# Four float attentions whose scores are formed a second time with keys on partitions, in an eight-core chain of attentions

## The chip, the cores and the metric

One Trainium2 chip, all 8 of its cores. There are 16 sequences; each core has two of them and all of the weights, and there is no traffic between cores. The metric is the device time in microseconds of the slowest core, as a median over runs; lower is better.

## The reference, cut to what matters

Four blocks in a row work on `x` (16 x 128 x 256, 16 heads of 16 features) and a context of the same shape. In the kernel they are eight passes, numbered by `t`:

- t = 0: a float attention over the normed context, with a mask over keys; rms norm behind it.
- t = 1: a float attention over the raw context, with a mask that is also multiplied into the exponentials, and 1e-9 added to their sum; layer norm behind it.
- t = 2, 3: attentions over int8-rounded q, k, v and rounded weights (the quantised ones).
- t = 4: a gated feed-forward.
- t = 5: a float attention over the context, no mask.
- t = 6: a float self-attention with a mask over pairs of query and key.
- t = 7: a feed-forward.

```python
scores = jnp.einsum('bhqd,bhkd->bhqk', q, k) * scale
scores = jnp.where(mask[None, None], -jnp.inf, scores)      # t = 6
attn = jax.nn.softmax(scores, axis=-1)
out = jnp.einsum('bhqk,bhkd->bhqd', attn, v)
# t = 1:
m = jnp.max(scores, axis=-1, keepdims=True)
e = jnp.exp(scores - m) * mask
probs = e / (jnp.sum(e, axis=-1, keepdims=True) + 1e-09)
```

## The kernel before

Each of the two sequences of a core (b = 0, 1) is a tile of 128 tokens and has four PSUM banks of 512 float columns. The 16 heads of an attention lie in four chunks of four heads; chunk c is bank c, 128 queries on partitions by 4 x 128 keys. Chunk r is also a strip of 32 partitions of `qT` and `k_heads`: the score products contract over 32 rows (`k_heads` holds two heads' features in a strip, each with the other's rows zeroed), so that four strips of the array work side by side.

The steps of a float attention, by their names in the order: `mask` (biases into the banks, products with `ident_b` or `strip_row`), `score` (L734: q stationary, keys moving, 256 columns), `max` (VectorE, L1165, one reduction for each bank, negated), `clamp` (L1176, for masked ones), `exp` (ScalarE, L938: one exponential for each head, since the bias is the head's own maximum of each query), `flip` (TensorE, L749: each head's 128x128 weights turned so that keys lie on partitions), `first` or `evac` (copy out of PSUM: ScalarE L945 in t = 0, 5, 6; VectorE L1218 in t = 1, with the mask's weight), `values` (L768 or L764: 32 output features by 128 queries, four column strips side by side), and the sums: in t = 0, 5, 6 VectorE adds `prob` up (`total`, L1225), inverts (`inv_denom`, L1247), GpSimd spreads it (`spread`, L1368), TensorE turns it (`spin`, L779), ScalarE keeps it (`spin_keep`, L950), and VectorE multiplies (`settle`, L1254). In t = 1 the sums ride in a column of `v_float`, and the result is turned back and forth (`lift`, `back`, `share`, `attend`, `att_keep`). Then `out` (L801) and `sum`.

What sets the order of the work: every engine's program is one list, `SCHEDULE`, written out by hand in the file (an entry is the sequence, the step, its chunk or half). Each engine runs through it in order and picks its own steps; a step waits on semaphores and all behind it on that engine wait with it. The two sequences alternate in it. Some entries are there for the clock alone: `rest`, `churn` (L843), products of `stirred` whose result is not used. Weights come by DMA from the start on, in the order of the passes.

```python
if a.quantised:
    last = act.activation(prob[b][:, h, :], src, ACT.Exp, bias=bias, scale=d_score[:, i:i + 1], accum_out=sums[b][:, h:h + 1])
else:
    last = act.activation(prob[b][:, h, :], src, ACT.Exp, bias=bias)
```

Of the kernel before, what the change touches and what calls it, by code (L numbers as in the profile page):

```python
# [13 lines left out]
P = 128  # L14
BATCHES, S, D, H = 16, 128, 256, 16
B = BATCHES // CORES
DH = D // H
# [14 lines left out]
SUMS = DH  # L32
# [34 lines left out]
class Attention:  # L67


    def __init__(self, index, weights, kv, pre_g, pre_b, bq=None, bk=None, bv=None, bias=None,  # L70
# [11 lines left out]
        self.guard = {"batch": (1e-30, ALU.max), "weights": (1e-9, ALU.add)}.get(mask)  # L82

        self.weighted = mask == "weights"
        self.summed = not self.quantised and not self.weighted

    def taken_by_act(self, c):
        return self.summed
# [64 lines left out]
def softmax_and_values(p):  # L153

    if p.quantised:
# [3 lines left out]
    stages = ("mask1 mask3 mask0 mask2 score0 score1 max0 clamp0 exp0 max1 clamp1 exp1 flip0 max2 clamp2 evac0 exp2 "  # L159
              "flip1 max3 clamp3 values0 evac1 exp3 flip2 values1 evac2 flip3 values2 evac3 values3").split()  # L160
    left_out = {None: ["mask0", "mask1", "mask2", "mask3", "clamp0", "clamp1", "clamp2", "clamp3"], "batch": ["mask1", "mask2", "mask3"]}.get(p.mask, [])
    stages = [stage for stage in stages if stage not in left_out]
    if p.summed:
        stages = [stage.replace("evac", "first") for stage in stages]
        for c in range(NC):
            stages.insert(stages.index("exp%d" % c) + 1, "total%d" % c)
    return stages


def round_of_statistics(kind, rms):  # L170
# [4 lines left out]
NUMBERED = ["mask", "score", "max", "clamp", "exp", "invert", "scale", "weigh", "press", "round", "flip", "first", "evac", "values", "q", "q_keep", "q_widen", "k_keep", "gate",  # L175
            "denom", "inv_denom", "lift", "back", "share", "total", "spread", "spin", "spin_keep", "settle", "up", "gelu", "mix", "down"]
# [7 lines left out]
def settling(p):  # L184

    guard = ["denom"] if p.guard else []
    if p.summed:
        return [step + half for half in "01" for step in guard + ["inv_denom", "spread", "spin", "spin_keep", "settle"]]
    return [step + half for half in "01" for step in ["lift", "back"] + guard + ["inv_denom", "share"]] + ["attend", "att_keep"]
# [23 lines left out]
def chain_stages(b):  # L213
    stages = numbered(["ctx_turn"] + round_of_statistics("ctx", True) + ["ctx_keep", "stats_x", "aggr_x", "square_x", "ctx_norm", "norm_turn",
                       "norm_keep", "power_x"], 0)
    stages += keys_and_values(0) + numbered(["clear"] + (["consts", "late_consts"] if b == 0 else ["mask_turn", "mask_keep"]), 0)
# [8 lines left out]
1clear 0clear 0ctx_turn 0stats_ctx 0aggr_ctx 0square_ctx 1restof0 0stats_x 0power_ctx 0norm_keep 0restof0 0aggr_x  # L225
0ctx_norm 0restof0 0square_x 0norm_turn 0power_x 1restof0 0norm 0dve_take 0ctx_keep 0turn 0k 0act_take 0consts 0q0
0k_keep0 1stats_ctx 0v 0q_keep0 1aggr_ctx 0k_keep1 1square_ctx 0q1 0v_keep 1power_ctx 1ctx_turn 1stats_x 0q_keep1
0mask0 1ctx_keep 1ctx_norm 0score0 0late_consts 1norm_keep 1norm_turn 0score1 0max0 1k 1aggr_x 0clamp0 1square_x 0max1
1power_x 1mask_turn 1v 0max2 1mask_keep 0exp0 1norm 1turn 1v_keep 0clamp1 1k_keep0 1act_take 0flip0 0exp1 1dve_take
1k_keep1 1q0 0max3 1q1 0first0 0clamp2 0total0 0flip1 1q_keep0 1q_keep1 0values0 0total1 0exp2 1mask0 1score0 0denom0  # L230
0clamp3 0inv_denom0 0exp3 1score1 0total2 0spread0 0flip2 1max0 0first1 0flip3 0total3 0first2 0values1 1clamp0
# [70 lines left out]

FLOAT = [a.index for a in ATTENTIONS if not a.quantised]
QUANTISED = [a.index for a in ATTENTIONS if a.quantised]
SUMMED = [a.index for a in ATTENTIONS if a.summed]
GUARDED = [a.index for a in ATTENTIONS if a.guard]
CLAMPED = [a.index for a in ATTENTIONS if a.mask or a.quantised]

# [1120 lines left out]
```

## Time and profile before

| | us |
|---|---|
| median of 3 runs, slowest core | 188.83 (186.29 to 189.26) |
| span of the profiled execution, slowest core | 184.4 (the 8 cores: 181.0 to 184.4) |
| median less that span | 4.4 |
| busy in the span: TensorE | 157.9 (86%) |
| VectorE | 135.1 (73%) |
| ScalarE | 116.8 (63%) |
| GpSimd | 39.9 (22%) |

The profiled execution's own time is its span of 184.4 us; what a run has around it (start and end) is in the 188.83 and not in the span. "PE" is TensorE, "PEld" its weight loads, "DVE" VectorE, "ACT" ScalarE. A TensorE that is busy has a product in flight; products overlap, so busy is more than what they would take in a dense stream. PEclk is the share of 2.4 GHz that was granted. In time the passes lie about so: t = 0 from 14 to 34 us, t = 1 from 34 to 56, the quantised ones to 98, the gated feed-forward to 131, t = 5 to 148, t = 6 to 167, the last feed-forward to the end.

### The profile page before, as it was taken

Reading aid. Unit: us, or ns where it says so; the run is one execution under the profiler, and the core shown is the slowest. Engines: PE = TensorE matmul, PEld = TensorE weight load, DVE = VectorE, ACT = ScalarE, POOL = GpSimd, SP = SyncE. Lnnn points to the kernel's source line nnn. Section 1 sums busy time; section 2 is a strip of 40 time slices with the busy share of each in tenths; the row PEclk is TensorE's granted clock in tenths of the full one; section 3 lists DMA queues with packets and bytes.
Section 4 is the critical chain, followed back from the end, with each engine's and each line's share of the span. In section 5 each row is a group of like instructions: output and inputs, shape, how many; then the busy total and the mean of one; then the engine's idle time right before and its main releaser. Section 6 shows DMA issues by size and latency. Waiting matters only on the chain.

```text
span 184.4 us, 3784 instructions; the slowest of 8 cores (181.0 to 184.4 us)
## 1 busy us (share of the span) xinstructions
PE 157.9 (86%) x1319; PEld 116.9 (63%) x1319; DVE 135.1 (73%) x428; ACT 116.8 (63%) x394; POOL 39.9 (22%) x66
## 2 busy tenths in 40 slices
PE   1599999999978736968877998999997999899994
PEld 1185676765636612754546995899665667569893
DVE  5368999689977969789797777664839669993300
ACT  0505898259713899956945991279569429996340
POOL 6211002130023143521602441110141220110400
PEclk9969999999999995597899999999999999999999
DMA  5849651619962429300000000000000000000000
GB/s 103 206 97 302 225 194 48 198 51 293 316 256 79 166 68 338 109 0 4 0 0 2 5 0 0 0 4 2 0 4 0 0 0 5 0 4 0 0 28 28
DMA packets 7306, 14.44 MB, mean 78 GB/s; under 512 B 1016, under 2 KB 5624, under 8 KB 6904
## 3 DMA queue, kind: packets, MB, share of 16 engines
q1 hardware_dynamic: 6704, 13.85, 24.2%
q10 hardware_dynamic: 584, 0.36, 0.9%
q8 instruction: 10, 0.16, 0.3%
q14 instruction: 8, 0.07, 0.1%
HBM read 13.95 MB, written 0.26 MB: 77 GB/s over the span
## 4 chain that ended last, share of the span: by engine, by line
PE 53%; ACT 24%; DVE 15%; issue 3%; DMA 2%; POOL 2%; DVEq 0%
ACT prob L938 9%; PE ps L631 8%; PE ps L818 8%; ACT prob L935 8%; PE ps L801 6%; PE ps L670 5%; PE ps L749 5%; PE ps L734 4%; PE ps L833 4%; PE ps L768 4%; PE ps L684 2%; DVE neg_max_raw L1165 2%; DMA ident<-in_ident 2%; DVE probT L1216 2%; POOL rstd L1340 2%
## 5 line engine op out<-in xcount | busy, mean ns | idle before, releaser
L938 ACT ACTIVATE prob<-ps,neg_max 128x128 f32<-128x128 f32 x128 | 35.0, 412 | 2.5 <-DVE neg_max L1176 1.3
L935 ACT ACTIVATE prob<-ps,neg_max,d_score 128x128 f32<-128x128 f32 x64 | 28.4, 485 | 5.8 <-DVE neg_max L1174 5.7
L1165 DVE TENSOR_REDUCE neg_max_raw<-ps 128x4 f32<-128x512 f32 x40 | 26.3, 680 | 2.1 <-PE ps L734 1.7
L818 PE MATMUL ps<-hT,w 128*128 128x128 f32 x192 | 22.5, 276 | 0.5 <-ACT hT L911 0.5
L818 PEld LDWEIGHTS ps<-hT,w 128*128 128x128 f32 x192 | 22.0, 192 | 1.2 <-ACT hT L911 1.1
L1340 POOL TENSOR_TENSOR rstd<-moments,power 128x1 f32<-128x1 f32 x14 | 7.8, 558 | 59.0 <-DVE moments L1073 59.0
L749 PE MATMUL ps<-ident,prob 128*128 128x128 f32 x128 | 19.1, 281 | 1.3 <-ACT prob L938 1.1
L631 PE MATMUL ps<-hT,weights 128*128 128x128 f32 x128 | 18.3, 289 | 1.4 <-DVE hT L1148 0.9
L631 PEld LDWEIGHTS ps<-hT,weights 128*128 128x128 f32 x128 | 16.3, 197 | 4.1 <-DVE hT L1148 1.6
L749 PEld LDWEIGHTS ps<-ident,prob 128*128 128x128 f32 x128 | 14.0, 141 | 5.6 <-ACT prob L938 3.6
L1361 POOL TENSOR_TENSOR prob<-prob,prob_scale 128x512 f32<-128x512 f32 x12 | 12.6, 1047 | 20.6 <-DVE prob_scale L1189 20.6
L911 ACT ACTIVATE hT<-ps,fvec 128x128 f32<-128x128 f32 x14 | 6.4, 459 | 15.0 <-PE ps L684 15.0
L801 PE MATMUL ps<-weights,attT 128*128 128x256 f32 x48 | 14.8, 437 | 1.0 <-DVE attT L1254 0.7
L1225 DVE TENSOR_REDUCE sums<-prob 128x4 f32<-128x512 f32 x24 | 15.5, 670 | 0.1
L935 ACT ACTIVATION_READ_ACCUMULATOR prob<-ps,neg_max,d_score 128x1 f32 x64 | 14.8, 231 | 0.0
L945 ACT ACTIVATE probT<-ps 128x512 f32<-128x512 f32 x24 | 13.9, 682 | 1.4 <-PE ps L749 1.3
L833 PE MATMUL ps<-w,prob 128*128 128x256 f32 x64 | 14.7, 380 | 0.0
L833 PEld LDWEIGHTS ps<-w,prob 128*128 128x128 f32 x64 | 11.8, 190 | 1.4
L976 ACT ACTIVATE prob<-ps,fvec 128x128 f32<-128x128 f32 x32 | 8.9, 376 | 5.5 <-PE ps L818 5.4
L801 PEld LDWEIGHTS ps<-weights,attT 128*128 128x128 f32 x48 | 9.3, 213 | 4.5 <-DVE attT L1254 1.6
L1355 POOL TENSOR_TENSOR x<-x,rvec 128x256 f32<-128x256 f32 x14 | 10.1, 725 | 9.5 <-PE ps L684 9.5
L734 PE MATMUL ps<-k_heads,qT 32*128 32x256 f32 x128 | 10.1, 406 | 0.0
(134 smaller groups left out, 274.2 us busy)
## 6 DMA issues: line engine op xcount, KB each, us to landing
weights<-in_attention_weights SPq DMA_DIRECT2D x5, 768.0 KB, 9.0
w<-in_L_xattn_ff_w SPq DMA_DIRECT2D x1, 2048.0 KB, 12.4
w<-in_L_xattn_w SPq DMA_DIRECT2D x2, 1024.0 KB, 11.0
rvec<-in_row_constants SPq DMA_DIRECT2D x1, 1664.0 KB, 10.3
weights<-in_attention_weights SPq DMA_DIRECT2D x48, 32.0 KB
w<-in_L_xattn_ff_w SPq DMA_DIRECT2D x1, 1024.0 KB, 17.1
weights<-in_attention_weights SPq DMA_DIRECT2D x2, 256.0 KB, 7.5
prob<-in_ctx SPq DMA_DIRECT2D x2, 128.0 KB, 5.3
```

The costliest lines, as they stand in the source:

```text
L631: last = pe.matmul(dst(mt), weights[:, a.index, which, kt, mt * P:(mt + 1) * P], src[:, kt, :], start=(kt == 0), stop=(kt == KT - 1))
L734: last = pe.matmul(bank(b, r)[:, kt * HC * S:(kt + 1) * HC * S], q[strip, kt, :], k_heads_of(a, b)[strip, kt, :, :], start=(a.mask is None ...
L749: last = pe.transpose(dst[:, j, :], src[:, c * CH + j, :], one[:, :])
L801: last = pe.matmul(y_out(b), attT[b][:, kt, :], weights[:, a.index, 3, kt, :], start=(kt == 0), stop=(kt == KT - 1))
L818: last = pe.matmul(dst[:, j * S:(j + 1) * S], w1[f.index][:, kt, c0:c0 + P], hT[b][:, kt, :], start=(kt == 0), stop=(kt == KT - 1))
L833: last = pe.matmul(down_out(f, b), hidden[b][:, m, :], w2[f.index][:, m, :], start=(m == 0), stop=(m == MT - 1))
L935: last = act.activation(prob[b][:, h, :], src, ACT.Exp, bias=bias, scale=d_score[:, i:i + 1], accum_out=sums[b][:, h:h + 1])
L938: last = act.activation(prob[b][:, h, :], src, ACT.Exp, bias=bias)
L945: act.activation(probT[b][:, heads_slice(c), :], heads_of(chunk_bank(b, c)), ACT.Identity).then_inc(probT_by_act[b], 1)
L1165: dve.tensor_reduce(dst[b][:, hs], heads_of(chunk_bank(b, c)), AX_X, ALU.max, negate=True).then_inc(done[b], 1)
L1225: dve.tensor_reduce(sums[b][:, heads_slice(c)], prob[b][:, heads_slice(c), :], AX_X, ALU.add).then_inc(totalled[b], 1)
L1361: pool.tensor_tensor(prob[b][:, hs, :], prob[b][:, hs, :], prob_scale[b][:, hs].unsqueeze(2).broadcast_to([P, CH, S]), ALU.mult).then_inc( ...
```

## The change

In the four float attentions the exponentials are no longer turned. The first scores (queries on partitions) now serve the maxima alone. `max` writes the negated maxima of a chunk into `nm_wide`, `tip` turns those of two chunks with one 128x128 transpose, and `tip_keep` copies them (with the floor, on VectorE, where there is a mask; else on ScalarE) into `nm_rows`, where a row holds one head's maxima, by query. `lay` then fills two banks again, keys on partitions: for each head one product of 32 rows with `one_hot`, which lays the negated maxima of the head's queries on all 128 key partitions, and one product of 32 rows with the head's keys stationary and the queries moving. In t = 1 and 6 a product with `ident_b` puts the turned mask in first. One exponential for each bank, 128x512, writes `probT`, with no evacuation behind it. `values` is as before, and beside it each chunk has four products with `ones_pairs` that sum `probT` over keys into rows of the shape of the result; VectorE inverts those, 128x128 for a half (`sums_invert`, behind a ScalarE copy with the guard in t = 0 and 1), and `settle` multiplies. In t = 1 the mask's weight is multiplied into `probT` (`ease`), and the turning back and forth is gone. `clamp`, `total`, `spread`, `spin`, `lift`, `back`, `share`, `attend` and `first` are gone. In t = 0 the mask over keys becomes the exponential's bias, one value for a partition (`key_bias`). `SCHEDULE` is written anew from end to end, with 8 entries of `rest` in place of 8 and none of `churn` in place of 6. The quantised attentions and the feed-forwards do the same instructions as before.

```diff
 def settling(p):
-    guard = ["denom"] if p.guard else []
-    if p.summed:
-        return [step + half for half in "01" for step in guard + ["inv_denom", "spread", "spin", "spin_keep", "settle"]]
-    return [step + half for half in "01" for step in ["lift", "back"] + guard + ["inv_denom", "share"]] + ["attend", "att_keep"]
+    return [step + half for half in "01" for step in (["sums_keep"] if p.guard else []) + ["sums_invert", "settle"]]
...
+        one_hot = sb("one_hot", [P, CH, P], F32)
+        ones_pairs = sb("ones_pairs", [P, HC, STRIP], F32)
+        nm_wide = pair(sb, "nm_wide", [P, HALVES, P], F32)
+        nm_rows = pair(sb, "nm_rows", [P, S], F32)
...
+            def tip(t, half, b):
+                a = PASSES[t]
+                pe.wait_ge(nm_found[b], NC * FLOAT.index(a.index) + (half + 1) * NC // HALVES)
+                pe.transpose(nm_out(b, half), nm_wide[b][:, half, :], ident[:, :]).then_inc(nm_tp[b], 1)
+
+            def lay(t, half, b):
+                a = PASSES[t]
+                chunks = range(half * NC // HALVES, (half + 1) * NC // HALVES)
+                pe.wait_ge(nm_kept[b], HALVES * FLOAT.index(a.index) + half + 1)
...
+                if a.mask in ("weights", "pairs"):
...
+                    for r in chunks:
+                        pe.matmul(chunk_bank(b, r), ident_b[:, :], bias[:, :].unsqueeze(1).broadcast_to([P, CH, S]),
+                                  start=True, stop=False, skip_group_check=True)
+                for j in range(CH):
+                    for r in chunks:
+                        strip = slice(r * STRIP, (r + 1) * STRIP)
+                        pe.matmul(chunk_bank(b, r)[:, j * S:(j + 1) * S], one_hot[strip, j, :], nm_rows[b][strip, :],
+                                  start=(j == 0 and a.mask not in ("weights", "pairs")), stop=False, skip_group_check=True)
+                for kt in range(KT):
+                    for m in range(HC):
+                        for r in chunks:
+                            strip = slice(r * STRIP, (r + 1) * STRIP)
+                            j = kt * HC + m
+                            last = pe.matmul(chunk_bank(b, r)[:, j * S:(j + 1) * S], k_heads_of(a, b)[strip, kt, m, :], qT[b][strip, kt, :],
+                                             start=False, stop=True, skip_group_check=True)
...
-                for j in range(CH):
-                    last = pe.transpose(dst[:, j, :], src[:, c * CH + j, :], one[:, :])
...
+                if not a.quantised:
+                    for j in range(CH):
+                        last = pe.matmul(sums_out(b, half)[j * STRIP:(j + 1) * STRIP, :], ones_pairs[:, m, :],
+                                         source[:, c * CH + j, :], start=False, stop=(m == HC - 1), skip_group_check=True)
...
+                if not a.quantised:
+                    act.wait_ge(laid[b], NC * FLOAT.index(a.index) + c + 1)
+                    act.activation(probT[b][:, heads_slice(c), :], heads_of(chunk_bank(b, c)), ACT.Exp,
+                                   bias=key_bias[:, b:b + 1] if a.mask == "batch" else 0.0).then_inc(exp_done[b], 1)
+                    return
...
-                        last = act.activation(prob[b][:, h, :], src, ACT.Exp, bias=bias)
...
-                act.activation(probT[b][:, heads_slice(c), :], heads_of(chunk_bank(b, c)), ACT.Identity).then_inc(probT_by_act[b], 1)
...
+            def ease(t, c, b):
...
+                dve.tensor_tensor(probT[b][:, hs, :], probT[b][:, hs, :], mask_weightT[:, :].unsqueeze(1).broadcast_to([P, CH, S]),
+                                  ALU.mult).then_inc(eased[b], 1)
...
-                dve.tensor_reduce(sums[b][:, heads_slice(c)], prob[b][:, heads_slice(c), :], AX_X, ALU.add).then_inc(totalled[b], 1)
...
+                dve.reciprocal(row_inv[b][:, half, :], src).then_inc(row_inverted[b], 1)
```

## Rows read from the trace of the kernel before

**Rows 1.** The head of the profile page.

```profile
span 184.4 us, 3784 instructions; the slowest of 8 cores (181.0 to 184.4 us)
...
```

**Rows 2.** Stretches: start:end, length, busy us (records) by engine, PEclk, DMA.

```profile
...
14.00:34.00 20.00, 19.12 (x192) 13.58 (x192) 18.22 (x64) 14.81 (x50) 2.27 (x6) 1.00 0.61 193
34.00:56.00 22.00, 20.29 (x190) 12.76 (x189) 18.81 (x56) 12.40 (x44) 3.05 (x5) 1.00 0.66 218
56.00:98.00 42.00, 31.18 (x236) 21.19 (x234) 35.52 (x116) 30.83 (x120) 13.89 (x16) 0.84 0.26 83
...
115.00:131.00 16.00, 16.00 (x124) 14.37 (x125) 10.82 (x28) 10.73 (x30) 1.27 (x2) 1.00 0.01 2
131.00:148.00 17.00, 15.35 (x151) 10.58 (x150) 11.63 (x31) 10.89 (x32) 4.26 (x9) 1.00 0.00 1
148.00:167.00 19.00, 18.11 (x182) 12.24 (x181) 16.33 (x45) 15.30 (x51) 2.95 (x7) 1.00 0.01 2
...
```

**Rows 3.** The chain that ended last: start us, us, what.

```profile
...
22.00 0.86 PE ps L734 x16
...
24.13 0.36 PE ps L768 x8
24.75 0.62 PE ps L768 x16
25.62 0.87 PE ps L670 x4
...
28.33 1.78 PE ps L749 x16
...
36.05 0.86 PE ps L717 x4
...
40.07 3.13 ACT prob L938 x12
...
117.05 1.78 PE ps L631 x16
...
```

**Rows 4.** TensorE groups from 148 to 167 us: records, busy, mean ns.

```profile
...
L749 PE MATMUL ps<-ident,prob 128*128 128x128 f32 x32 | 4.7, 279 | 0.4 <-ACT prob L938 0.4
L631 PE MATMUL ps<-hT,weights 128*128 128x128 f32 x24 | 3.3, 279 | 0.0
L768 PE MATMUL ps<-probT,v_summed 128*32 128x128 f32 x64 | 3.2, 283 | 0.3 <-ACT probT L945 0.2
L734 PE MATMUL ps<-k_heads,qT 32*128 32x256 f32 x32 | 2.6, 413 | 0.0
L717 PE MATMUL ps<-pair_bias,ident_b 128*128 128x512 bf16 x8 | 2.2, 382 | 0.0
L801 PE MATMUL ps<-weights,attT 128*128 128x256 f32 x5 | 1.5, 398 | 0.0
L779 PE MATMUL ps<-ident,inv_wide 128*128 128x128 f32 x4 | 1.3, 322 | 0.2 <-ACT inv_T L950 0.2
L670 PE MATMUL ps<-weights,hT 128*128 128x256 f32 x4 | 1.0, 380 | 0.0
...
```

**Rows 5.** Groups of ScalarE and VectorE, whole run.

```profile
...
L938 ACT ACTIVATE prob<-ps,neg_max 128x128 f32<-128x128 f32 x128 | 35.0, 412 | 2.5 <-DVE neg_max L1176 1.3 <-DVE neg_max L1165 1.1
...
L1225 DVE TENSOR_REDUCE sums<-prob 128x4 f32<-128x512 f32 x24 | 15.5, 670 | 0.1
...
L945 ACT ACTIVATE probT<-ps 128x512 f32<-128x512 f32 x24 | 13.9, 682 | 1.4 <-PE ps L749 1.3
...
L1176 DVE TENSOR_SCALAR neg_max<-neg_max_raw 128x4 f32<-128x4 f32 x24 | 3.7, 159 | 0.0
L950 ACT ACTIVATE inv_T<-ps 128x128 f32<-128x128 f32 x12 | 3.6, 300 | 3.3 <-PE ps L779 3.3
...
L1182 DVE RECIPROCAL inv_sum<-sums 128x4 f32<-128x4 f32 x16 | 2.6, 170 | 3.0 <-ACT prob L935 2.7
...
L1247 DVE RECIPROCAL inv_denom<-sums 128x8 f32<-128x8 f32 x8 | 1.5, 192 | 0.1
...
```

More of the change, by code:

```diff
@@ L80, in __init__ @@
         self.quantised = delta is not None
[L82 to L88, printed above, removed]
+        self.guard = {"batch": 1e-30, "weights": 1e-9}.get(mask)
+        self.floored = mask is not None
 class FeedForward:
@@ L158, in softmax_and_values @@
                 "values1 evac2 round3 flip3 values2 evac3 values3").split()
[L159 to L162, printed above, removed]
-    if p.summed:
[L164 to L167, printed above, removed]
+    ease = " ease%d" if p.mask == "weights" else ""
+    masks = {"batch": "mask0 ", "weights": "mask1 mask3 mask0 mask2 ", "pairs": "mask1 mask3 mask0 mask2 "}.get(p.mask, "")
+    halves = ["lay0 exp0", "exp1", "lay1 exp2", "exp3"]
+    if ease:
+        halves = [half + ease % c for c, half in enumerate(halves)]
+    return (masks + "score0 score1 max0 max1 tip0 max2 tip_keep0 max3 " + halves[0] + " tip1 tip_keep1 " + " ".join(halves[1:])
+            + " values0 values1 values2 values3").split()
 def round_of_statistics(kind, rms):
     return [step + kind for step in ["stats_", "aggr_"] + (["square_"] if rms else []) + ["power_"]]
-NUMBERED = ["mask", "score", "max", "clamp", "exp", "invert", "scale", "weigh", "press", "round", "flip", "first", "evac", "values", "q", "q_keep", "q_widen", "k_keep", "gate",
-            "denom", "inv_denom", "lift", "back", "share", "total", "spread", "spin", "spin_keep", "settle", "up", "gelu", "mix", "down"]
+NUMBERED = ["mask", "score", "max", "clamp", "exp", "invert", "scale", "weigh", "press", "round", "flip", "evac", "values", "q", "q_keep", "q_widen", "k_keep", "gate",
+            "tip", "tip_keep", "lay", "ease", "sums_keep", "sums_invert", "settle", "up", "gelu", "mix", "down"]
 def numbered(names, t):
@@ L304 @@
 QUANTISED = [a.index for a in ATTENTIONS if a.quantised]
-SUMMED = [a.index for a in ATTENTIONS if a.summed]
+CLAMPED = [a.index for a in ATTENTIONS if a.quantised]
 GUARDED = [a.index for a in ATTENTIONS if a.guard]
-CLAMPED = [a.index for a in ATTENTIONS if a.mask or a.quantised]
+EASED = [a.index for a in ATTENTIONS if a.mask == "weights"]
 ROUND_OF_CTX, ROUND_OF_X = 0, 1
@@ L324, in q_products @@
     return KT * a.index + mt + 1
-def taken_before(a, c, by_act):
-    return sum(other.taken_by_act(n) == by_act for other in ATTENTIONS[:a.index + 1] for n in range(NC if other is not a else c))
 def round_before(t):
@@ L789, in attend @@
-            def attend(t, c, b):
-                a = PASSES[t]
-                pe.wait_ge(att_ready[b], HALVES)
-                for kt in range(KT):
-                    last = pe.transpose(turned(b)[:, kt * S:(kt + 1) * S], att[b][:, kt * P:(kt + 1) * P], ident[:, :])
-                last.then_inc(att_tp[b], 1)
+                half, m = c // HC, c % HC
+                source = (probT_q if a.quantised else probT)[b]
+                for j in range(CH):
+                    last = pe.matmul(attT_out(a, b, half)[j * STRIP:(j + 1) * STRIP, :], v_pairs_of(a, b)[:, half, j, m * STRIP:(m + 1) * STRIP],
+                                     source[:, c * CH + j, :], start=(m == 0), stop=(m == HC - 1), skip_group_check=True)
```

379 lines of the change are left out of this document (179 added, 200 removed).

## The prediction, made before the changed kernel was timed

> **What bounds the kernel now.** I read the head of the page first, then the stretches, then the chain, then the groups by line of one stretch. The medians of the runs, 188.83 us, stand 4.4 us above the profiled span of 184.4 [rows 1]; my sum is made in the span, and the 4.4 us go on top. The four float attentions lie in four stretches of 20, 22, 17 and 19 us, 78 together [rows 2]. In them TensorE has something in flight for 19.12, 20.29, 15.35 and 18.11 us, 72.9 in all: the reader is to see that only 5.1 us are quite empty, with the clock at its upper level (1.00). VectorE and ScalarE are busy 16.33 and 15.30 of 19 in the last of them. So three engines are near full, and in the chain the pieces of TensorE alternate with one of ScalarE of 3.13 us, twelve exponentials of single heads [rows 3].
>
> Busy is not dense, though, so the next question is how much of the stretch TensorE needs if nothing makes it wait. The chain has dense pieces: 16 transposes in 1.78 us (0.111 each), 16 records of a 128x128 float product in 1.78 (0.111), 4 of 256 columns in 0.87 (0.218), 16 score records in 0.86 (0.054), 4 mask products of 512 bf16 columns in 0.86 (0.215) [rows 3]. For `values`, 8 records alone take 0.36 and 16 take 0.62, so 8 more cost 0.26, 0.033 each. Two points matter in counting. A float product stands in the trace as two records: the code has 16 score products for two sequences, the stretch has 32 records; it has 32 value products and 64 records. A transpose is one record: 32 and 32 [rows 4]. And four strips share the array: 0.054 is a quarter of the 0.218 that a record of 256 columns takes on the whole array.
>
> The stretch from 148 to 167 us, record by record [rows 3, 4]: 32 x 0.111 = 3.55 transposes, 24 x 0.111 = 2.66, 64 x 0.033 = 2.11 values, 32 x 0.054 = 1.73 scores, 8 x 0.215 = 1.72 masks, 5 x 0.218 = 1.09, 4 x 0.111 = 0.44, 4 x 0.218 = 0.87. That is 14.2; two small groups not shown add about 1. So 15.2 of 19 us, and the room is 3.8 us, a fifth. A fifth of 78 is 15.6 us of room in the float stretches; the ends that I keep are 13 and 20.
>
> **The change, TensorE.** For one sequence in one attention:
> - `lay`, both halves: 16 `one_hot` products and 16 with the keys, 128 columns each, float, so 64 records. A half has only two strips to alternate between. A strip alone takes what the array takes for 128 columns, 0.111 a record; two side by side give 0.0545. 64 x 0.0545 = 3.5 us. No row has two strips, so the bounds: were all four at work it would be 0.027, 1.75 us; were there no overlap 0.111, 7.1 us. I take the middle, as it is nearest to the score row, in which a strip holds its full rate beside others.
> - masks again in t = 1 and 6: 4 x 0.215 = 0.86.
> - sums by ones: 16 products of the shape of `values`, 32 records x 0.033 = 1.06 (0.9 to 1.5, by the piece of 8 in 0.36).
> - two `tip`: 0.22.
> - gone: 16 transposes, 1.78; two `spin`, 0.22; in t = 1 instead of the spins four `back` and two `attend`, 0.67.
>
> Over the eight (four attentions, two sequences): 28.0 + 4 x 0.86 = 3.4, + 8.5, + 1.8, less 14.2, less 6 x 0.22 = 1.3 and 2 x 0.67 = 1.3. The sum is +24.9 us of dense TensorE work. In the stretch of t = 6 alone it is 2 x (3.5 + 0.86 + 1.06 + 0.22 - 1.78 - 0.22) = 7.3 against a room of 3.8: even with no idle left, that stretch is 3.5 us longer. Over all four it is 24.9 - 15.6 = +9.3 (5 to 12 by the ends of the room).
>
> **ScalarE.** Gone are 128 exponentials, 35.0 us busy, 24 copies, 13.9, and 12 copies of inverses, 3.6 [rows 5]. In come 32 exponentials of 128x512; the copy of that shape takes 13.9 / 24 = 0.58, so 18.6; and 4 + 8 small copies of at most 0.3, 3.6. That is about -30 us, and none of it comes straight off the time: it lies beside a TensorE that needs longer. What it is worth is the idle time of TensorE that it ends, which is in the room already.
>
> **VectorE.** Gone are 24 additions, 15.5 us, 24 clamps, 3.7, and the small inversions, 1.5 and as much again [rows 5]. In come 12 floored copies, 3.6 at the 0.3 of ScalarE's copies of inverses, and 16 inversions of 128x128. An inversion of 4 columns takes 0.170 and one of 8 takes 0.192 [rows 5], 5.5 ns more for each column; 128 columns make 0.170 + 124 x 0.0055 = 0.85 us, and all 16 make 13.6. Bounds: 0.3, as that copy of 128x128, and 3.1, if all of the 0.192 went by columns (0.024 each), which the small step from 4 to 8 columns speaks against. So VectorE is relieved by some 6 us net and stays at 14 or so of the longer stretch of t = 6; it is not the bound. The Trainium skill ("VectorE: DVE Perf Modes", First, the fixed hardware budget) says that the reciprocal is an iterative divide with a repeat count of 8, which as an estimate is 8 cycles of 0.96 GHz a column, 1.07 us for 128. By it VectorE's sum would be 3.5 us more, at no change of the total.
>
> The inversion is now on the path: the sums come out with the last `values`, and then follow inversion 0.85 and `settle` before `out`, where before the inverse was mostly ready. Behind that inversion on VectorE's list wait the other sequence's `max` and statistics. Cover for it is the other sequence's `lay`, 1.75 a half, which the new order puts between; without the cover it costs 8 x 1.1 = 9 us.
>
> The path has a second new piece: `max` of two chunks, `tip` 0.33, copy 0.3, before the first `lay` can start. Beside it stand the other sequence's keys, queries and values products.
>
> **Elsewhere.** Six warm products leave a stretch where TensorE is busy 31.18 of 42 us; removing them gives nothing, and the clock there averages 0.84 already [rows 2]. It may fall for longer, or, since TensorE comes out of t = 1 with more to do, shorter: -1 to +3. The first microseconds get a few more constants (`one_hot`, 128x512): 0 to 0.5.
>
> **What idle is left.** The stretch from 115 to 131 shows 16.00 busy of 16.00, so this order can be dense where TensorE has work of the other sequence at hand [rows 2]. In the float ones each pass end still has sum, statistics, power and norm in a row, and TensorE waits behind the last exponential of each attention. No idle at all is the best case, and 15.6, all of it as now, the worst. I take about 1 us a stretch, 4.1, nearer the best, as ScalarE's queue has become short: 24.9 - 15.6 + 4.1 = 13.4. The span is then 184.4 + 13.4 = 197.8, the time 202.2, rounded to 202.
>
> **The rivals.**
> 1. *The idle stays.* The chain of each sequence (maxima, tip, copy, lay, exponential, values, inversion, settle, norm) is as long as the old one, and two sequences don't fill it. Then the whole 24.9 us come on top: 184.4 + 24.9 + 4.4 = 213.7, say 209 to 214. For it: two new links, and in-order queues. Against: ScalarE's 3.13 us pieces leave the path [rows 3].
> 2. *No overlap of two strips.* `lay` takes 7.1 us in place of 3.5: 28 more, 230. Against: the score rows.
> 3. *Faster: ScalarE and VectorE were the bound and the lay products are cheap.* The mechanism is `lay`: if its records ran at 0.027, it would add 14 us in place of 28, and the total 10.9, less than the room of 15.6. With no idle left the time is 188.8 - 4.7 = 184.1, and 186 with 2 us of it. The sign turns where the 512 `lay` records of the four attentions cost 28.0 - 9.3 = 18.7 us, 0.0365 each. For it: two stretches show ScalarE and VectorE over 80% busy. Against: it needs a strip to pass 128 columns in half of what the array takes, and no row has that.
> 4. *Same.* The room is 20 and not 15.6, so +4.9, no idle remains, and the new order also gains in the quantised stretch, of whose 42 us VectorE leaves 6.5 free [rows 2]; with 0 to 5 of these the time is 189 to 194.
>
> **How the numbers follow.** Chances: forecast (197 to 207) 0.58; rival 1 0.19; rival 2 0.05; rival 3 0.06; rival 4, which with a little idle reaches to 196, 0.12, two thirds of it within 2%. Of rival 3, 0.05 is faster by over 2%. A change of 2% is 3.8 us, about what a measurement of this kernel can tell from none: faster below 185.1, slower above 192.6. Faster 0.05, same 0.09, slower 0.86. The range reaches from within rival 4, 192, to rival 1 but for its tail, 213; some 0.2 is left out.
>
> **What would show it.** In the changed kernel the four stretches grow by 2 to 5 us each, with TensorE over 95% busy and its dense sum over 88%; a `lay` half of t = 5 takes 1.75 to 2.0 us with two records starting per 0.11; ScalarE falls under 90 us; 16 inversions near 0.85 us; the chain through the float stretches is TensorE nearly alone. The forecast is wrong if `lay` records come at under 0.04 us, if TensorE stands empty for more than 8 us in the four stretches, or if the quantised stretch moves by more than 3 us.

## The result, and the profile after

The changed kernel took 220.0 us (median of 4 runs, 216.97 to 223.6); in the same session the kernel before took 188.2, so the ratio is 1.164, with a 95% interval of 1.157 to 1.171. That is some 31 us more, slower as forecast, and outside the range of 192 to 213. The profiled execution's slowest core has a span of 215.1 us, against 184.4 before [rows 1]. (In some executions of any of these kernels one die's cores run at a lower clock than the other's and take longer; the ratios leave these out, and as the profiles shown below of the one-exponential, four-strip and no-maxima kernels come from such executions, nothing rests on their spans.)

The head of the profile page after, the engines' busy times, and the chain's shares by engine:

```profile
span 215.1 us, 4908 instructions; the slowest of 8 cores (208.3 to 215.1 us)
...
PE 183.6 (85%) x1964; PEld 147.5 (69%) x1964; DVE 141.1 (66%) x396; ACT 86.0 (40%) x266; POOL 38.3 (18%) x54
...
PE 61%; DVE 26%; ACT 5%; issue 3%; POOL 2%; DMA 1%; SPq 0%; DVEq 0%
```

Where are the 31 us? A milestone that both traces have is the second sequence's sum at the end of each pass. From one to the next (t = 0 counted from 14 us), the four float attentions grew by 6.1 (t = 0), 7.2 (t = 1), 7.9 (t = 5) and 6.0 us (t = 6): 79.9 before, 107.1 after. The stretch t = 2 to 4 went from 75.8 to 77.2, the last feed-forward from 12.5 to 14.3. So the float attentions have 27.2 of the 30.7 us of span. The last feed-forward's 1.8 us stand on every core, though it does the same instructions; no run explains them.

The stretches of after that answer to [rows 2], in the same columns (start:end, length, busy of PE, PEld, DVE, ACT, POOL, clock, DMA share, GB/s):

```profile
14.00:40.00 26.00, 24.99 (x366) 21.14 (x366) 18.02 (x55) 8.95 (x21) 1.27 (x2) 1.00 0.59 176
40.00:69.00 29.00, 25.63 (x345) 18.52 (x344) 21.94 (x48) 7.99 (x18) 3.10 (x5) 0.99 0.64 189
69.00:112.00 43.00, 30.45 (x228) 22.07 (x227) 37.68 (x116) 30.90 (x122) 14.13 (x15) 0.78 0.15 50
...
146.00:171.00 25.00, 22.99 (x304) 19.15 (x304) 12.11 (x25) 7.87 (x16) 1.79 (x3) 0.80 0.01 1
171.00:198.00 27.00, 25.45 (x356) 19.89 (x356) 16.44 (x37) 8.01 (x15) 2.52 (x4) 1.00 0.01 2
```

ScalarE is down to a third of each float stretch. TensorE is empty for 7.9 us in the four (5.1 before), and in t = 5 its granted clock averages 0.80, where before it was 1.00. VectorE, which was to be relieved, is busy for 141.1 us against 135.1 before, and its share of the chain rose from 15% to 26%.

The chain from 40 to 69 us (t = 1; start us, us, what):

```profile
45.31 0.11 PE ps L748
...
46.15 1.08 PE ps L733 x16
47.22 0.26 PE ps L748
47.48 0.43 PE ps L762 x2
47.91 1.09 PE ps L767 x16
49.00 0.89 PE ps L774 x16
...
60.25 1.09 PE ps L767 x16
61.34 0.94 PE ps L774 x16
62.28 0.59 ACT probT L944
...
62.90 0.52 DVE probT L1200
...
65.28 0.89 DVE row_inv L1258 x2
```

`lay` (L767 `one_hot`, L774 keys) stands in the chain whole, 1.98 us a half, and the pass ends through one exponential, the mask's weight, and two inversions in a row. At the second sequence's end, from 62 us on, TensorE has only that sequence's values and sums and two unused products, and then stands idle for 2.55 us, up to 67.44. The elapsed time for all four passes: from the second sequence's first score to its `out` took 11.1, 13.9, 10.8 and 12.5 us before and takes 14.8, 21.6, 17.4 and 15.7 after, 21.2 more in all, of which 4.4 in t = 5 are the clock, as the cores below show.

The groups of after that answer to [rows 4, 5]:

```profile
L944 ACT ACTIVATE probT<-ps 128x512 f32<-128x512 f32 x24 | 13.0, 595 | 28.4 <-PE ps L774 28.4
...
L767 PE MATMUL ps<-nm_rows,one_hot 32*128 32x128 f32 x256 | 20.4, 302 | 0.5 <-DVE nm_rows L1193 0.5
...
L774 PE MATMUL ps<-qT,k_heads 32*128 32x128 f32 x256 | 18.6, 288 | 0.0
L813 PE MATMUL ps<-weights,attT 128*128 128x256 f32 x48 | 15.1, 442 | 4.0 <-DVE attT L1247 3.4
...
L800 PE MATMUL ps<-probT,v_summed 128*32 128x128 f32 x256 | 14.1, 295 | 0.0
L804 PE MATMUL ps<-probT,ones_pairs 128*32 128x128 f32 x256 | 14.0, 286 | 0.8 <-issue 0.8
...
L1258 DVE RECIPROCAL row_inv<-ps 128x128 f32<-128x128 f32 x8 | 7.6, 955 | 4.9 <-PE ps L804 4.8
L1258 DVE RECIPROCAL row_inv<-row_sums 128x128 f32<-128x128 f32 x8 | 7.3, 936 | 1.3 <-ACT row_sums L959 1.3
```

And the chain of the slowest core in t = 5, where the clock falls:

```profile
152.22 0.97 DVE row_inv L1258
...
153.57 1.20 DVE nm_wide L1178 x2
154.76 0.88 DVE row_inv L1258
...
155.94 1.29 DVE nm_wide L1178 x2
157.23 0.04 issue
157.28 0.41 PE ps L748
157.69 2.01 PE ps L767 x16
```

For five microseconds VectorE's list is the chain: inversion, maxima of the other sequence, inversion, maxima. Then the 16 `one_hot` records take 2.01 us in place of 1.09. Two windows on core 3, the slowest:

```profile
154.00:158.00 4.00, 2.42 (x20) 1.33 (x10) 3.83 (x8) 0.54 (x2) 0.00 (x0) 0.92 0.00 0
158.00:166.00 8.00, 8.00 (x94) 7.35 (x96) 1.54 (x4) 2.52 (x5) 1.24 (x2) 0.50 0.01 2
```

Core 2 (208.3 us) reaches the same place of its program 2.4 us earlier, so its windows for the same work are these:

```profile
151.60:155.60 4.00, 2.42 (x26) 1.41 (x16) 3.83 (x8) 0.54 (x2) 0.00 (x0) 1.00 0.00 0
155.60:163.60 8.00, 7.20 (x136) 6.18 (x133) 4.37 (x10) 2.52 (x5) 1.24 (x2) 1.00 0.01 2
```

On core 3 the clock at its lower level (0.50) follows a TensorE that was busy 2.42 of 4 us and waited twice, 0.59 and 0.93 us. Core 2 was busy the same 2.42 of 4, with the same two waits, and keeps the upper level; so does core 7, and the other five, with the same 2.42 and the same waits, lose it. Core 0 reaches the first wait at 152.40 us of its span, core 2 at 152.43, and core 0 loses the clock all the same. What TensorE did there therefore does not by itself say on which core the clock falls. What the fall costs can be read: the pass t = 5 takes 24.4 to 24.8 us on the six cores where it fell, and 20.3 on cores 2 and 7, about 4.4 less.

### The profile page after: what moved, and what is told of

It is laid out like the page before. It is cut to its first block, busy times and chain, and to the rows that moved or that the text cites. A ratio compares the mean times of both kernels' runs of the same rounds, so it can differ in the third digit from the quotient of the medians.

```text
span 215.1 us, 4908 instructions; the slowest of 8 cores (208.3 to 215.1 us)
## 1 busy us (share of the span) xinstructions
PE 183.6 (85%) x1964; PEld 147.5 (69%) x1964; DVE 141.1 (66%) x396; ACT 86.0 (40%) x266; POOL 38.3 (18%) x54
## 4 chain that ended last, share of the span: by engine, by line
PE 61%; DVE 26%; ACT 5%; issue 3%; POOL 2%; DMA 1%; SPq 0%; DVEq 0%
PE ps L767 9%; PE ps L774 7%; PE ps L830 7%; PE ps L633 7%; PE ps L845 7%; PE ps L813 5%; DVE row_inv L1258 4%; PE ps L733 4%; ACT prob L951 3%; PE ps L669 3%; PE ps L800 3%; DVE neg_max_raw L1178 2%; PE ps L683 2%; PE ps L804 2%; DVE nm_wide L1178 2%
## 5 line engine op out<-in xcount | busy, mean ns | idle before, releaser
L1178 DVE TENSOR_REDUCE nm_wide<-ps 128x4 f32<-128x512 f32 x32 | 20.5, 681 | 6.7 <-PE ps L733 6.7
L944 ACT ACTIVATE probT<-ps 128x512 f32<-128x512 f32 x24 | 13.0, 595 | 28.4 <-PE ps L774 28.4
L767 PE MATMUL ps<-nm_rows,one_hot 32*128 32x128 f32 x256 | 20.4, 302 | 0.5 <-DVE nm_rows L1193 0.5
L767 PEld LDWEIGHTS ps<-nm_rows,one_hot 32*128 32x128 f32 x256 | 17.1, 203 | 5.0 <-issue 4.4
L633 PEld LDWEIGHTS ps<-hT,weights 128*128 128x128 f32 x128 | 17.8, 211 | 3.7 <-DVE hT L1158 1.6
L774 PE MATMUL ps<-qT,k_heads 32*128 32x128 f32 x256 | 18.6, 288 | 0.0
L774 PEld LDWEIGHTS ps<-qT,k_heads 32*128 32x128 f32 x256 | 17.3, 205 | 0.0
L804 PE MATMUL ps<-probT,ones_pairs 128*32 128x128 f32 x256 | 14.0, 286 | 0.8 <-issue 0.8
L951 ACT ACTIVATION_READ_ACCUMULATOR prob<-ps,neg_max,d_score 128x1 f32 x64 | 14.4, 225 | 0.0
L800 PE MATMUL ps<-probT,v_summed 128*32 128x128 f32 x256 | 14.1, 295 | 0.0
L1356 POOL TENSOR_TENSOR x<-x,rvec 128x256 f32<-128x256 f32 x14 | 11.2, 802 | 10.8 <-PE ps L683 10.8
```

Source lines behind the costliest of these rows:

```text
L633: last = pe.matmul(dst(mt), weights[:, a.index, which, kt, mt * P:(mt + 1) * P], src[:, kt, :], start=(kt == 0), stop=(kt == KT - 1))
L767: pe.matmul(chunk_bank(b, r)[:, j * S:(j + 1) * S], one_hot[strip, j, :], nm_rows[b][strip, :], start=(j == 0 and a.mask not in ("weights" ...
L774: last = pe.matmul(chunk_bank(b, r)[:, j * S:(j + 1) * S], k_heads_of(a, b)[strip, kt, m, :], qT[b][strip, kt, :], start=False, stop=True, ...
L800: last = pe.matmul(attT_out(a, b, half)[j * STRIP:(j + 1) * STRIP, :], v_pairs_of(a, b)[:, half, j, m * STRIP:(m + 1) * STRIP], source[:, ...
L804: last = pe.matmul(sums_out(b, half)[j * STRIP:(j + 1) * STRIP, :], ones_pairs[:, m, :], source[:, c * CH + j, :], start=False, stop=(m == ...
L944: act.activation(probT[b][:, heads_slice(c), :], heads_of(chunk_bank(b, c)), ACT.Exp, bias=key_bias[:, b:b + 1] if a.mask == "batch" else ...
```

## The experiments

Three theories. *Path* (theory B in the texts below that name one): what was put on a sequence's own path (products between maxima and exponential, the inversion between values and `out`) counts nearly in full, wherever other engines stand. *Total* (theory A): TensorE's dense sum sets the time, and a product counts the same in any place. *Clock* (theory C): part of the time is the lower clock in t = 5. Each run below was timed in three rounds; ratios are to the kernel before. The changed kernel itself, timed once more, gave 1.160 (1.151 to 1.170). The one-exponential run has two theories of its own, A and R, about ScalarE.

**The inversion replaced by a copy** (the division is left out: `row_inv` holds the sums).

```diff
-dve.reciprocal(row_inv[b][:, half, :], src)
+dve.tensor_copy(row_inv[b][:, half, :], src)
```

> The changed kernel with the 16 inversions of 128x128 replaced by copies of the same shape: the division of the four float attentions is left out, everything else stays. In the changed kernel an inversion took 0.95 us and a 128x128 copy from PSUM takes about 0.29, so VectorE is relieved by 16 x 0.66 = 10.6 us. Theory A (TensorE is the bound of the float stretches and what it does there comes on top one for one): only the waits of TensorE ahead of out (3.4 us) can go, 2 to 3 us faster. Theory B (the new path through VectorE, maxima and inversion in one in-order queue, is what lengthened the stretches): row_inv is 3.9% of the chain, 8.4 us, and 6 to 8 us go. Theory C (part of the loss is the half clock from 157 to 168 us): if the shorter wait keeps the clock up, some 5 us more than A or B says, with PEclk near 1.0 in t = 5; else nothing.

Measured 206.9 us, 1.106 (1.100 to 1.111): 11 us less. Sixteen halves of 0.95 us, 15 in all, are worth far more than nothing, so the cover that the forecast gave the inversion isn't there; but the clocks of the cores rose too (0.950 to 0.966), and in t = 5 the clock fell on none of the eight, so this run mixes two causes. It is taken apart below.

**`lay` for all four chunks at once**, four strips side by side, after both tips.

```diff
+if half == 0:
+    return
-chunks = range(half * NC // HALVES, (half + 1) * NC // HALVES)
+chunks = range(NC)
```

> Both halves of lay are done at once, at the place of the second, so that neighbouring products lie in four strips in place of two; the computation is the same. lay had 64 records at 0.055 us for a sequence and attention; with four strips at work a record should cost 0.027, 14 us less TensorE work in all, at the price that the first exponentials start only when both tips are done. Theory A: 8 to 12 us faster. Theory B (path through VectorE): 0 to 3 us faster or slower, as the exponentials start later. If strips do not overlap beyond two, the records stay at 0.055 and the time is the same or slower by the later start.

Measured 219.7 us, 1.174 (1.169 to 1.179): no gain. Its chain in t = 1:

```profile
51.76 1.10 PE ps L768 x32
52.86 0.93 PE ps L775 x32
53.79 0.58 ACT probT L945
54.40 2.50 DVE probT L1201 x4
...
57.09 0.87 DVE row_inv L1259
```

32 records take what 16 took, so `lay` fell by half (16 us of TensorE by the pieces), and the time did not. The total theory, by which a product counts the same in any place, is refuted. What was won came back as waits: this order lets no exponential start before all four chunks are laid, and TensorE's waits ahead of `out` and of `values`, 4.0 and 0.0 us in the changed kernel, are here:

```profile
L814 PE MATMUL ps<-weights,attT 128*128 128x256 f32 x48 | 16.5, 476 | 7.9 <-DVE attT L1248 7.3 <-DVE attT L1265 0.6
...
L801 PE MATMUL ps<-probT,v_summed 128*32 128x128 f32 x256 | 13.5, 283 | 5.7 <-DVE probT L1201 3.2 <-ACT probT L945 2.4
```

**The maxima laid in bf16**, so that a `one_hot` product is one record (the maxima are rounded).

```diff
-one_hot = sb("one_hot", [P, CH, P], F32)
-nm_rows = pair(sb, "nm_rows", [P, S], F32)
+one_hot = sb("one_hot", [P, CH, P], BF16)
+nm_rows = pair(sb, "nm_rows", [P, S], BF16)
```

> nm_rows and one_hot are bf16 in place of float32, so the subtracted maxima are rounded to bf16, which changes the shift of a softmax and no more. The 128 products with one_hot become one record each in place of two, at half the time for a column: 256 records x 0.055 = 14.0 us become 128 x 0.027 = 3.5, 10.5 us less TensorE work, with no other step moved. Theory A: 8 to 11 us faster. Theory B: 1 to 3 us. Theory C adds nothing unless the clock moves.

Measured 204.2 us, 1.093 (1.089 to 1.097): 13 us less. The group in the new trace:

```profile
L767 PE MATMUL ps<-nm_rows,one_hot 32*128 32x128 bf16 x128 | 6.3, 217 | 0.5 <-DVE nm_rows L1193 0.5
```

Busy fell from 20.4 to 6.3 us. Here, with the halves kept, less `lay` is less time. Again the clocks rose (0.932 to 0.949), and in t = 5 the clock fell on no core, so the 13 us contain what the clock cost there.

**Six products for the clock alone in t = 5**, as the kernel before has them elsewhere.

```diff
-0sums_invert1of5 1tip0of5 0settle1of5 1tip_keep0of5 1max2of5 0outof5 ...
+0sums_invert1of5 0churn3of5 0churn3of5 1tip0of5 0settle1of5 1tip_keep0of5 1max2of5
+0churn3of5 0churn3of5 0churn3of5 0churn3of5 0outof5 ...
```

> Six bf16 products of 512 columns whose result is not used are put where TensorE waited in t = 5 (two ahead of the second sequence's first tip, four ahead of the first sequence's out), into a bank that is free there; 0.215 us each, 1.3 us. Theory C: the clock stays at its upper level in t = 5 on the cores where it fell, and these come down to the others, from 212 to 215 to about 208 to 210: 3 to 6 us faster. Without theory C: the same or up to 1 us slower.

Measured 212.3 us, 1.136 (1.132 to 1.141): 5 us less for work that computes nothing. The windows of its slowest core, and of its chain the same `one_hot` piece:

```profile
154.00:158.00 4.00, 3.82 (x27) 1.97 (x24) 3.83 (x8) 0.55 (x2) 0.00 (x0) 1.00 0.00 0
158.00:166.00 8.00, 7.20 (x134) 6.17 (x131) 4.23 (x10) 2.52 (x5) 1.24 (x2) 1.00 0.01 2
```

```profile
157.48 1.09 PE ps L767 x16
```

All eight cores of this execution keep the clock here and take 20.3 us for t = 5, as cores 2 and 7 did. So the clock in t = 5 is 4 to 5 us of the 31, and the piece is back at 1.09.

**On the kernel before: one exponential a bank in the float attentions** (128 become 32; the maxima are not subtracted, scores are multiplied by 0.01).

```diff
+if not a.quantised:
+    act.activation(prob[b][:, heads_slice(c), :], heads_of(chunk_bank(b, c)), ACT.Exp, bias=0.0, scale=0.01)
+    return
```

> The kernel before with one exponential of 128x512 for each bank of the float attentions in place of four of 128x128; the maxima are found and waited for as before but not subtracted (the scores are scaled by 0.01 so that nothing overflows), so what is computed is another softmax. It does alone what the change does for ScalarE: 128 exponentials, 35.0 us busy, become 32, 18.6 us at the copy's 0.58; flips and copies stay. Theory A (ScalarE's work was mostly beside TensorE's): 2 to 5 us faster than before, so the relief that the change bought was worth little. Theory R (ScalarE's exponentials were on the path, 15.9 us of the chain, and half of that goes): 6 to 9 us faster, and what ate the rest of the change's cost must be larger by so much.

Measured 187.5 us, 0.996 (0.992 to 1.000).

```profile
L931 ACT ACTIVATE prob<-ps 128x512 f32<-128x512 f32 x32 | 18.6, 596 | 7.7 <-DVE neg_max L1179 6.1 <-DVE neg_max L1168 1.3
```

The 35.0 us of [rows 5] have become 18.6, the pieces of 3.13 us are gone from the path, and it is worth 0 to 1.6 us. ScalarE now waits for the maxima of VectorE (6.1 us), and the chain has moved there: from 129 to 170 us VectorE's additions (`total`) are 16% of it and its maxima 10%. So ScalarE's relief, the step on which the forecast let the idle time end, buys next to nothing alone. The change also takes those additions away and puts the inversions in; the two reliefs without the inversions were not tried on the kernel before.

**Maxima in bf16 and the six products together**, then **the same with the copy for the inverse** (division left out).

> The changed kernel with both earlier edits that keep the result: maxima and one_hot in bf16 (204.2 us alone) and six warm products in t = 5 (5 us faster alone). If the two are of different causes (TensorE work, clock): 199 to 202 us. If the bf16 maxima had already taken away the wait in which the clock fell in t = 5: 203 to 205.

> As the run with bf16 maxima and warm products, and the 16 inversions replaced by copies, which leaves the division out. Alone the copies gave 11 us. If TensorE work, clock and the path through the inversion add up: 188 to 192 us, and the three together explain nearly all of the change's loss. If they hide each other (one wait shared by two causes): 193 to 198.

Measured 1.084 (1.073 to 1.096) and 1.042 (1.035 to 1.050). The best version of the new form that computes all of it is thus still 8% slower than the kernel before. The six products add little to the bf16 maxima (1.093 alone, and the intervals overlap): in t = 5 both kernels take 18.0 to 18.1 us on all eight cores, so the bf16 maxima had already taken the fall of the clock away, as the second expectation has it. The single gains, 11, 13 and 5 us, make 23 together and not 29, since each of the first two contains the clock.

**The copy for the inverse with the six products** (division left out), which takes the first experiment apart.

> The changed kernel with the six warm products and copies in place of the 16 inversions (the division is left out). Against the run with warm products alone it isolates the inversion at a steady clock. If the inversion is on each sequence's path (0.67 us more than a copy, twice in each of 8 attentions, 10.6 us, of which the part that the other sequence covers is free): 203 to 206 us. If the 11 us that copies gave alone were half clock: 208 to 210.

Measured 207.6 us, 1.105 (1.099 to 1.111), the same as the copy alone and between the two expectations. With the clock in t = 5 kept up in both, the copy is worth 1.136 - 1.105 = 0.031, 6 us, of the 10.6 by which the inversions last longer than copies, so somewhat over half and not nearly all, as the path theory has it; the other 5 of its 11 were the clock, which a shorter VectorE list holds up as well. The floats of `one_hot` are worth 0.052 between two warm kernels and 0.063 between two warm ones with the copy, 10 to 12 us.

**The products of the sums left out** (the divisor is taken from the values in their place).

```diff
-if not a.quantised:
+if False:
     for j in range(CH):
         last = pe.matmul(sums_out(b, half)...
...
-src = sums_out(b, half)
+src = attT_out(a, b, half)
```

> The changed kernel without the 128 products with ones_pairs; the inversion and the guard read the result's own bank in their place, so the sums are left out of the computation and every step of VectorE and ScalarE stays. TensorE has 256 records less, 0.027 each in a dense stretch, 7 us. Theory A (TensorE work counts one for one): 6 to 8 us faster. Theory B (the path through VectorE sets the time): the inversion can start 0.2 to 0.4 us earlier in each of 8 attentions, 1 to 3 us faster.

Measured 218.7 us, 1.160 (1.147 to 1.173): no gain in the time of the slowest core. In the profiled execution four cores had a mean clock of 0.959 and ended at 205.9 to 206.7 us, where the changed kernel's two cores at 0.958 ended at 208.3: about 2 us for 256 records, 6.9 us of TensorE. On the others the clock fell more often (means of 0.905 to 0.935), which hid it. With the six products as well:

> The changed kernel with the six warm products in t = 5 and without the 128 sum products (the inversion reads the result's bank, so the sums are left out of the computation). Against the run with warm products alone (1.136 of before) it isolates 7 us of dense TensorE work at a steady clock. TensorE work one for one: 1.10, 205 to 206 us. Partly absorbed, as when such products were added to the kernel before (3.0 us for 5.2): 207 to 209. Not at all: 211 to 213.

Measured 214.0 us, 1.140 (1.134 to 1.145), against 1.136 with the sums. The cores at 0.958 to 0.959 ended at 206.4 to 206.6, against 207.5 to 209.6 at 0.959 with the sums; elsewhere the clock fell again (core 2, 212.0 us at 0.918). This was meant as a comparison at one clock and isn't one; what it bears is 1 to 3 us for the sums.

**On the kernel before: 96 products of that shape whose results are not used** (they lie in the same banks and disturb the sums kept there).

```diff
+if a.summed:
+    for j in range(CH):
+        last = pe.matmul(bank(b, 2 * half)[j * STRIP:(j + 1) * STRIP, S:2 * S], ident[:, 0:STRIP], probT[b][:, c * CH + j, :], ...)
```

> The kernel before with the change's sum products added for nothing: behind the values of each chunk in t = 0, 5 and 6, four products of the same shape into a part of a bank that is free, whose result is not used. 96 products, 192 records, 5.2 us of dense TensorE work at 0.027. If TensorE has the room that the prediction took from the profile of before (a fifth of the float stretches) and its work there can be absorbed: 0 to 1.5 us slower. If TensorE work comes on top one for one even in the kernel before: 4 to 6 us slower.

Measured 189.5 us, 1.016 (1.012 to 1.020): 3.0 us for 192 records, 5.2 us dense. So even in the kernel before, with its room of a quarter, TensorE's work behind `values` counted by 58%, not by nothing up to the room and in full beyond it. In this edit `values` reports itself done only behind the added products, so `settle` starts later too; how much of the 3.0 us is that delay isn't shown.

**No maxima at all** (first scores, their masks, maxima, tips and `one_hot` products left out, scores multiplied by 0.25; keys products, exponentials, sums and inversions stay).

```diff
 def score(t, kt, b):
...
+    if not a.quantised:
+        return
...
 def tip(t, half, b):
...
+    return
...
 def lay(t, half, b):
...
-    pe.matmul(chunk_bank(b, r)[:, j * S:(j + 1) * S], one_hot[strip, j, :], nm_rows[b][strip, :], ...)
```

> The changed kernel without any maxima in the float attentions: first scores and first masks, maxima, tips, their copies and the products with one_hot are left out, and the exponential has no shift (the scores are scaled by 0.25 so that none overflows), so another softmax is computed. What is left is the second half of the change alone: scores with keys on partitions, one exponential for each bank, values, sum products, inversion. TensorE has some 26 us less, VectorE 20.5 us. If the length of each sequence's path is what costs: the path is shorter by two maxima 1.3, tip and copy 0.6 and one_hot 1.1 to 2.2, 3 to 4 us in each of 8 attentions, 24 to 33 us, so 184 to 193 us, about the time of before. If the loss came from the sums and the inversion or from the order: over 200 us.

Measured 194.2 us, 1.028 (1.020 to 1.035). Its chain in t = 1:

```profile
47.66 0.59 ACT probT L941
48.27 1.29 DVE probT L1199 x2
49.56 0.87 DVE row_inv L1257
...
50.82 0.87 DVE row_inv L1257
...
52.13 1.15 PE ps L810 x4
```

That is 1 us above the range that the path theory gave and far below the 200 of the other one. On seven of its cores (the eighth lost the clock in t = 0) the four float attentions take 80.1 to 81.8 us, against 77.5 to 80.2 on the eight cores before, though TensorE's dense work in them is some 49 us against 60: what was saved there became waiting. The new tail, from the exponential through the inversion to `out`, holds it: inversions are the largest line of this chain. The rest of the 5 us stands where the instructions are the same: 1.8 in the last feed-forward and somewhat under 2 in t = 2 to 4.

**Two other places for the inversion**, both with bf16 maxima and the six products: as a power on GpSimd, and as the exponential of a negative logarithm on ScalarE.

```diff
-dve.reciprocal(row_inv[b][:, half, :], src)
+pool.tensor_tensor(row_inv[b][:, half, :], row_sums[b][:, half, :], minus_one[:, :], ALU.pow)
```

> Bf16 maxima and warm products as before, and the 16 inversions moved from VectorE to GpSimd (a power of minus one on 128x128 from a copy that ScalarE makes of the sums, now in all four float attentions); the result is the same. GpSimd's power of one column takes 0.55 us and nothing shows what 128 columns take. If it is near 1 us, VectorE's queue is relieved by 15 us at the same path: 196 to 200 us against the 201 to 204 of the run without it. If the power goes by columns at more than 10 ns each, the path grows by over 0.5 us in each attention and the time is 205 us or more.

```diff
-act.activation(row_sums[b][:, half, :], sums_out(b, half), ACT.Identity, ...)
-dve.reciprocal(row_inv[b][:, half, :], src)
+act.activation(row_sums[b][:, half, :], sums_out(b, half), ACT.Ln, ...)
+act.activation(row_inv[b][:, half, :], row_sums[b][:, half, :], ACT.Exp, scale=-1.0)
```

> Bf16 maxima, warm products, and the inversion made by ScalarE in two steps, the logarithm of the guarded sums and the exponential of its negative, 128x128 each, in place of VectorE's 0.95 us; the result is the same. ScalarE is idle for most of the float stretches, a step is about 0.3 us. If exponential and logarithm share their loaded table: two steps 0.7 us on an idle engine, VectorE 15 us lighter, 194 to 199 us against the 201 to 204 of the run with VectorE's inversion. If each change of function loads a table (1.28 us a load in the profile of before): 32 or more loads on the path, 215 us or more.

Measured 534.3 us (2.866) and 245.4 us (1.307, 1.301 to 1.314). The lines that say why:

```profile
L1363 POOL TENSOR_TENSOR row_inv<-row_sums,minus_one 128x128 f32<-128x128 f32 x16 | 332.4, 20783 | 47.9 <-ACT row_sums L960 47.9
```

```profile
L959 ACT ACT_TABLE_LOAD x15 | 19.2, 1283 | 0.3
L966 ACT ACT_TABLE_LOAD x15 | 19.2, 1283 | 0.3
```

A power on GpSimd takes 20.8 us on 128 columns; on ScalarE each change between logarithm and exponential loaded a table, 30 loads of 1283 ns. The Trainium skill ("ScalarE: Activation LUTs", Table sets: the hidden batching unit) names one set that holds both functions, by which one load would do; in this run the loads came at every change, so that rule is not what this program got.

## Why the prediction was wrong, by its own steps

- *Counts and rates of TensorE work* held. Inside the pieces of the chain the `lay` records of two strips run at 0.051 to 0.056 us (11 `one_hot` records in 0.56, 16 keys records in 0.89), for which 0.0545 was taken; with the start of each piece 16 `one_hot` records take 1.09; a half takes 1.98, at the upper end of 1.75 to 2.0. The record rate makes 28 for `lay`, the whole pieces 16 x 1.98 = 31.7. The sums cost 0.22 for 8, 6.9 in all, not 8.5. The added dense work is 23.5 by the rate and 27 by the pieces; 24.9 was forecast.
- *The inversion* measured 0.94 to 0.96 us, 0.85 forecast. The estimate worked out from the repeat count of 8 that the Trainium skill names ("VectorE: DVE Perf Modes", First, the fixed hardware budget) was 1.07; the trace lies between. Its size was near, its cover was not: 6 us are paid where the forecast counted nothing. At the end of a pass no `lay` of the other sequence is left, and in t = 5 it is VectorE that both inversions and the other sequence's maxima queue on, 5 us in a row; that this queue would matter was named and then priced at its cover.
- *ScalarE*: -30 us forecast, 86.0 measured ("under 90"). The 16 us of it that the one-exponential run takes off alone were worth 0 to 1.6 us of time.
- *VectorE* was to be relieved by 6 us (the forecast's own terms make 5). Its busy time rose by 6.0, and in the four float stretches from 65.0 to 68.5. It is busy for 48 to 76% of each of these stretches, but it stands in the path: its share of the chain went from 15% to 26%.
- **What idle is left** is the step that failed. The forecast let 15.6 us of room shrink to 4.1, "as ScalarE's queue has become short". Counted between the milestones, as time less the dense work of all TensorE records there, the waiting was 79.9 - 59.6 = 20.3 us before, and after it is 107.1 less 82.6 by the rate or 86.1 by the pieces, 21 to 24.5. Of this 4.4 is the lower clock in t = 5. On core 2, which kept the clock, it is 101.1 less 82 or 85.5, 16 to 19 us: the waiting shrank by 1 to 5 us, where 11.5 was forecast. TensorE's dense share of the float stretches on the slowest core is 77 to 80%, where over 88% was to be seen, and TensorE is busy over 95% in only one of the four. ScalarE's queue by itself was not what made TensorE wait: relieved alone on the kernel before it gave at most 1.6 us. The waits were of the sequence's own path, to a large part of the inversions: with copies in their place the same count gives 96.3 - 81.9 = 14.4 us, and with bf16 maxima and the six products as well 85.0 - 75.8 = 9.2. From its first score to its `out` the second sequence takes 21.2 us more in sum, 16.8 without the clock.
- *The clock* was asked about only in the quantised stretch (-1 to +3; measured +1.4). It fell in t = 5, on six of eight cores, behind TensorE's waits for `attT` (behind `row_inv`) and `nm_wide`: 4 to 5 us.
- *Rival 1*, that the idle stays, 213.7 us, is near what happened, with the clock on top: with the clock held by six products the ratio 1.136 makes 213.9. That closeness is partly chance, for its sum took all 24.9 us of TensorE work at full price, while the sum products cost 1 to 3 of 6.9, and the inversion, which is no TensorE work, added 6.

What the 31 us are, from the runs: clock in t = 5 some 5; the inversion's length beyond a copy 6; the float `one_hot` products 10 to 12, of the 11 to 14 of TensorE that bf16 takes away; and 8 that are left when these three are gone (1.042), which is the keys products of `lay`, the masks laid twice, sums, tips, the 1.8 us of the last feed-forward, less what was removed. How these last divide was not tried beyond the sums. Nor did any run change the order alone: `SCHEDULE` was written anew with the form, and how much of the waiting another order would cover is not shown. It is also open why the clock fell on six cores and not on two of the same run, when TensorE did the same on all of them before it.

## What to carry to other kernels

Before idle time is counted as room, find what ends it on the sequence's own path, and test that by relieving it alone: an engine that is busy 80% and stands in the chain can be worth next to nothing, as the next one is just behind it. Price added work by its place. In this kernel the products ahead of the exponential cost 10 to 12 us of the 11 to 14 that they last, the inversions ahead of `out` 6 of the 10.6 that they last beyond a copy, and products behind `values` 1 to 3 of 6.9 in the changed kernel and 3.0 of 5.2 in the kernel before. And where new waits come close together on TensorE, here 0.59 and 0.93 us, look at the granted clock behind them, on every core: it cost 4 to 5 us here, more than the waits. Compare cores at the same place of their programs and not at the same time, as they drift apart by microseconds.

## What the runs showed of the hardware

- Two strips of 32 rows side by side run 128 float columns at 0.051 to 0.056 us a record inside a piece (16 in 0.89 and 1.09 with its start), four at 0.029 to 0.034 (32 in 0.93 and 1.10 us): whether two or four are at work, a strip passes its own records at about the same rate.
- A reciprocal of 128x128 floats takes 0.94 to 0.96 us on VectorE, against 0.17 for 128x4 [rows 5]: (955 - 170) / 124 = 6.3 ns a column.
- An elementwise power on GpSimd takes 0.57 us for 128x1 and 20.8 us for 128x128, 160 ns a column.
- Of eight cores with the same program, TensorE busy 2.42 of 4 us and waits of 0.58 to 0.59 and 0.93 us, the granted clock fell to 0.50 on six and stayed at 1.00 on two. With six unused products in the waits (3.82 of 4 us busy on the slowest core) it stayed at 1.00 on all eight.
- In a program that alternates logarithm and exponential on ScalarE, 30 table loads of 1283 ns stand in the trace.
